# Delta stage: lanes' products in two pairs of PSUM banks, state part and turned keys by halves in turn, part of the keys' gates on ScalarE

## The diff under test

Odd lanes' products go to the first two banks of `chain`, even lanes' stay in `wide`; the waits follow. TensorE and ScalarE take the state part and the turned keys half by half in turn. While `n2` is not full, ScalarE scales the turned keys out, in 16 operations a half, in the place of VectorE. VectorE moves `less_state` one lane ahead. At the stage's start the engines wait for less of the constants: the four projections come ahead of the four decays.

```diff
--- before.py
+++ after.py
@@ -607,7 +607,8 @@
         chain = ctx.enter_context(nc.psum_tensor("ps_chain", [P, L, W], F32))
         wide = ctx.enter_context(nc.psum_tensor("ps_wide", [P, 2 * W], F32))
         room = [ctx.enter_context(nc.psum_tensor(f"ps_room{k}", [P, W], F32)) for k in range(2)]
-        wide_kq = wide[:].rearrange("p (m j c) -> p m j c", m=M, j=2)
+        wide_kq = [a.rearrange("p (m j c) -> p m j c", m=M, j=2)
+                   for a in (wide[:], chain[:, 0:2].rearrange("p b c -> p (b c)"))]
         blocks_ps = wide[:].rearrange("p (u s) -> p u s", s=Q)
         solved = [chain[:, b].rearrange("p (m v) -> p m v", m=M) for b in range(L)]
         of_heads = chain[:].rearrange("p (k r) c -> p k r c", k=2)
@@ -672,6 +673,9 @@
 
         def mode_at(e, g):
             return e * PAIRS + g
+
+        def keys_on_act(n, k):
+            return not n.full
 
         def of_pair(tile, k, r):
             return tile[:].rearrange("p (k l r) g v -> p k r l g v", k=2, l=2)[:, k, r]
@@ -790,7 +794,12 @@
 
             def products(n, b):
 
-                take(wide_read, 0, q["am_ready"], nth(n.n, b))
+                if b % 2 == 0:
+                    take(wide_read, 0, q["am_ready"], nth(n.n, b))
+                elif b > 1:
+                    pe.wait_ge(q["am_ready"], nth(n.n, b - 2))
+                elif n.n > 1:
+                    pe.wait_ge(q["w_ready"], nth(n.n - 2, 1))
                 pe.wait_ge(q["kr_ready"], n.n * H + 2 * b + 2)
                 if n.full:
                     pe.wait_ge(q["qr_ready"], n.f * H + 2 * b + 2)
@@ -798,7 +807,7 @@
                 for g in range(PAIRS):
                     for e, r in QUADRANTS:
                         of_head = kq[n.n % 2][half(e), 2 * b + r, g]
-                        mm = nc.tensor.matmul(wide_kq[half(r), mode_at(e, g), 0:both, :], of_head[:, 0, :],
+                        mm = nc.tensor.matmul(wide_kq[b % 2][half(r), mode_at(e, g), 0:both, :], of_head[:, 0, :],
                                               of_head[:, 0:both, :], start=True, stop=True)
                 mm.then_inc(q["kkq_ps"], 1)
 
@@ -857,6 +866,7 @@
             def solve(m, k):
 
                 if k == 0:
+                    pe.wait_ge(q["am_ready"], nth(min(m.n + 1, NC * NR - 1), L - 1))
                     pe.wait_ge(q["joined_copied"], 2 * (m.n + 1))
                     pe.wait_ge(q["placed"], 4 * (m.n + 1))
                 if m.n > 0:
@@ -934,10 +944,11 @@
                                                       skip_group_check=True)
                 mm.then_inc(q["ds_ps"], 1)
 
-            pe.wait_ge(q["const_b"], 1)
             S0 = SUBS[0]
             for b in range(L):
                 project(0, 0, b)
+            pe.wait_ge(q["const_b"], 2)
+            for b in range(L):
                 log_decays(S0, b)
             for b in range(L):
                 products(S0, b)
@@ -967,12 +978,12 @@
                         add_keys(m, 1)
                     if m.full:
                         outputs(m)
-                    if n:
-                        keys_with_state(n, 0)
-                        keys_with_state(n, 1)
+                for k in range(2):
+                    if m and n:
+                        keys_with_state(n, k)
+                    if n2:
+                        turn_keys(n, k)
                 if n2:
-                    turn_keys(n, 0)
-                    turn_keys(n, 1)
                     for b in range(L):
                         products(n2, b)
                         if n2.full:
@@ -1067,10 +1078,26 @@
                         ins = nc.scalar.activation(part, part, ACT.Copy, scale=gates[n.n % 2][:, b, i:i + 1])
                 ins.then_inc(q["ks_scaled"], 1)
 
-            act.wait_ge(q["const_b"], 1)
+            def fading_keys(n, k):
+                if n.n > 0:
+                    act.wait_ge(q["ds_ps"], 2 * (n.n - 1) + 2)
+                act.wait_ge(gates_in[n.n % 2], gates_loaded(n))
+                act.wait_ge(q["kt_ps"], 2 * n.n + k + 1)
+                for e in range(2):
+                    for l in range(2):
+                        b = 2 * k + l
+                        for g in range(PAIRS):
+                            o = (l * PAIRS + g) * DK
+                            i = mode_at(e, g)
+                            own = nc.scalar.activation(kt[:, b, i, :], room[e][:, o:o + DK], ACT.Copy,
+                                                       scale=gates[n.n % 2][:, b, M + i:M + i + 1])
+                    own.then_inc(q["kt_ready"], 1)
+
             S0 = SUBS[0]
             for b in range(L):
                 copy_x(0, 0, b)
+            act.wait_ge(q["const_b"], 2)
+            for b in range(L):
                 decays(S0, b)
             for m, n, n2 in periods:
                 if n:
@@ -1095,9 +1122,12 @@
                         copy_state(m, 1)
                     if m.full:
                         scale_outputs(m)
-                    if n:
-                        for b in range(L):
-                            scale_state_part(n, b)
+                for k in range(2):
+                    if m and n:
+                        scale_state_part(n, 2 * k)
+                        scale_state_part(n, 2 * k + 1)
+                    if n2 and keys_on_act(n2, k):
+                        fading_keys(n, k)
                 if n2:
                     if n2.full:
                         for b in range(L):
@@ -1176,11 +1206,11 @@
         @block.vector
         def _(dve):
             dve.wait_ge(q["const_in"], 48)
-            nc.vector.tensor_copy(identb[:], decay[:, 0, 1:3].rearrange("p m c -> p (m c)"))
-            nc.vector.tensor_copy(laterb[:], decay[:, 0, 0, :])
             nc.vector.memset(until[0:KR], 1.0)
             nc.vector.tensor_copy(since[:].rearrange("k h m c -> k h (m c)"),
                                   times(decay[0:2 * KR, 1].rearrange("k m c -> k (m c)"), H)).then_inc(q["const_b"], 1)
+            nc.vector.tensor_copy(identb[:], decay[:, 0, 1:3].rearrange("p m c -> p (m c)"))
+            nc.vector.tensor_copy(laterb[:], decay[:, 0, 0, :]).then_inc(q["const_b"], 1)
 
             nc.vector.memset(inv_room[:], 0.0).then_inc(q["inv_start"], 1)
             dve.wait_ge(q["inv_start"], 1)
@@ -1195,7 +1225,7 @@
                 dve.wait_ge(q["decay_ready"], nth(n.n, b))
                 dve.wait_ge(q["kkq_ps"], nth(n.n, b))
                 both = 2 if n.full else 1
-                nc.vector.tensor_tensor(akq[n.n % 2][:, b, :, 0:both, :], wide_kq[:, :, 0:both, :],
+                nc.vector.tensor_tensor(akq[n.n % 2][:, b, :, 0:both, :], wide_kq[b % 2][:, :, 0:both, :],
                                         decay[:, b].unsqueeze(2).broadcast_to([P, M, both, R]),
                                         ALU.mult).then_inc(q["am_ready"], 1)
 
@@ -1312,12 +1342,14 @@
                     lower_blocks()
                 if n:
                     back_to_rows(n)
-                if n2:
-                    fading_keys(n, 0)
-                    fading_keys(n, 1)
+                for k in range(2):
+                    if n2 and not keys_on_act(n2, k):
+                        fading_keys(n, k)
+                if n and m:
+                    less_state(n, 0)
                 for b in range(L):
-                    if n and m:
-                        less_state(n, b)
+                    if n and m and b + 1 < L:
+                        less_state(n, b + 1)
                     if n2:
                         decayed_products(n2, b)
                         if n2.full:
```

## The computation

```python
def step(S, inp):
    q_t, k_t, v_t, b_g, b_beta = inp
    S = S * jnp.exp(b_g)[..., None, None]
    kv = jnp.einsum('mbhk,mbhkv->mbhv', k_t, S)
    dv = (v_t[None] - kv) * b_beta[..., None]
    S = S + k_t[..., :, None] * dv[..., None, :]
    o_t = jnp.einsum('mbhk,mbhkv->mbhv', q_t, S)
    return (S, o_t)
S0 = jnp.zeros((M, B, H, DK, DV), jnp.float32)
_, ys = jax.lax.scan(step, S0, (qt, kt, vt, gt, bt))
o = jnp.einsum('tmbhv,hm->bthv', ys, mode_w)
```

## Baseline

| | before |
|---|---|
| time, median of 3 runs | 1363.97 us (1363.3 to 1366.01) |
| profiled execution, its own time | 1365.94 us |
| its span, slowest core | 1364.1 us (cores 1350.3 to 1364.1) |
| mean granted TensorE clock, slowest core | 0.731 of full speed |
| busy: TensorE, VectorE, ScalarE, GpSimd | 945.7, 979.2, 622.8, 692.0 us |
| TensorE idle ahead of the products (L801) | 56.7 us, nearly all until VectorE's L1198 |
| VectorE idle ahead of the products' masking (L1198) | 61.8 us, nearly all until L801 |
| VectorE idle ahead of the keys' scaling (L1292) | 69.0 us, until TensorE's L816 |
| ScalarE, scaling of the state part (L1067) | 480 operations, 99.8 us busy |

### One profiled run, no edit

The page is one execution under the profiler, slowest core; times in us unless marked ns, Lnnn a source line. Parts: engine busy times, 40 slices in busy tenths (PEclk is TensorE's granted clock), DMA queues, the critical chain, the costliest instruction groups (busy, mean ns, idle before and its releaser), DMA issues. The chain is left out here.

```text
span 1364.1 us, 44698 instructions; the slowest of 8 cores (1350.3 to 1364.1 us)
## 1 busy us (share of the span) xinstructions
PE 945.7 (69%) x19886; PEld 750.5 (55%) x19886; DVE 979.2 (72%) x1369; ACT 622.8 (46%) x1224; POOL 692.0 (51%) x660
## 2 busy tenths in 40 slices
PE   1452608578779678877978887897877566866775
PEld 0121306466667557767867775785866423642453
DVE  6664298899889898786978879797784154635543
ACT  1343205465556554553654645365556243524441
POOL 3300725745636976757795675679620164117302
PEclk9675556776677777858777785776867787878876
DMA  3001000000000000000000000000000520000000
GB/s 75 0 31 40 8 3 5 6 6 5 6 7 3 6 4 6 8 5 8 6 10 8 8 8 5 9 5 11 9 3 7 157 70 0 1 1 0 0 1 10
DMA packets 42656, 19.10 MB, mean 14 GB/s; under 512 B 32806, under 2 KB 40272, under 8 KB 42464
## 3 DMA queue, kind: packets, MB, share of 16 engines
q1 hardware_dynamic: 41600, 15.88, 4.6%
q10 hardware_dynamic: 864, 0.36, 0.1%
HBM read 12.46 MB, written 3.77 MB: 12 GB/s over the span
## 5 line engine op out<-in xcount | busy, mean ns | idle before, releaser
L1120 POOL TENSOR_TENSOR delta_rotated<-delta_x,cs 128x512 f32<-128x512 f32 x208 | 279.9, 1368 | 234.4 <-ACT delta_x L994 218.4
L1152 POOL TENSOR_TENSOR delta_w<-delta_v,modew 128x512 f32<-128x512 f32 x64 | 84.1, 1343 | 162.5 <-PE ps_chain L870 162.5
L1123 POOL TENSOR_TENSOR delta_kq<-delta_rotated 128x256 f32<-128x256 f32 x208 | 158.0, 781 | 0.0
L801 PE MATMUL ps_wide<-delta_kq 64*64 64x128 f32 (+1 forms) x2048 | 96.6, 354 | 56.7 <-DVE delta_akq L1198 54.7
L1019 ACT ACTIVATE delta_akq<-delta_invt 32x1024 f32<-32x1024 f32 x64 | 130.2, 2035 | 1.2
L801 PEld LDWEIGHTS ps_wide<-delta_kq 64*64 64x64 f32 x2048 | 79.1, 201 | 71.7 <-DVE delta_akq L1198 69.1
L816 PE MATMUL ps_room<-turn,delta_kq 64*64 64x64 f32 x1920 | 47.7, 259 | 98.7 <-DVE delta_kt L1292 85.9
L1198 DVE TENSOR_TENSOR delta_akq<-ps_wide,delta_decay 128x1024 f32<-128x1024 f32 (+1 forms) x64 | 65.4, 1022 | 61.8 <-PE ps_wide L801 61.2
L870 PE MATMUL ps_chain<-delta_w,delta_akq 64*64 64x64 f32 x2048 | 94.3, 277 | 18.3 <-ACT delta_akq L1034 18.3
L870 PEld LDWEIGHTS ps_chain<-delta_w,delta_akq 64*64 64x64 f32 x2048 | 92.1, 190 | 25.7 <-ACT delta_akq L1034 25.7
L1067 ACT ACTIVATE ps_chain<-ps_chain,delta_gates 128x64 f32<-128x64 f32 x480 | 99.8, 401 | 2.8 <-PE ps_chain L853 2.4
(11 more groups left out here) (268 smaller groups left out, 2178.9 us busy)
## 6 DMA issues: line engine op xcount, KB each, us to landing
delta_since<-scratch_rows_s SPq DMA_DIRECT2D x128, 5.0 KB
kept_wqkv<-in_wqkv SPq DMA_DIRECT2D x2, 768.0 KB
wh<-in_Wh SPq DMA_DIRECT2D x10, 128.0 KB, 3.7
scratch_rows_s<-setup_rows SPq DMA_DIRECT2D x2, 640.0 KB
scratch_o_s<-delta_across SPq DMA_DIRECT2D x20, 64.0 KB, 2.5
scratch_gate_s<-setup_gate SPq DMA_DIRECT2D x2, 400.0 KB, 2.7
mix_oin<-scratch_o_s SPq DMA_DIRECT2D x1, 768.0 KB, 7.0
kept_w<-in_w SPq DMA_DIRECT2D x2, 341.0 KB
```

The source lines that it names most:

```text
L801: mm = nc.tensor.matmul(wide_kq[half(r), mode_at(e, g), 0:both, :], of_head[:, 0, :], of_head[:, 0:both, :], start=True, stop=True)
L1120: nc.gpsimd.tensor_tensor(rotated[r][:], x, cs[:, :, 2 * b + r], ALU.mult).then_inc(q["rot_product"], 1)
L1123: nc.gpsimd.tensor_tensor(kq[n.n % 2][:, 2 * b + r, :, j, :], rotated[r][:, 0], rotated[r][:, 1], ALU.add).then_inc(done, 1)
L1152: nc.gpsimd.tensor_tensor(w_[b][:], times(v_[:, b, :], M), over(modew[:, b * M:(b + 1) * M], DV), ALU.mult).then_inc(q["vm_ready"], 1)
```

## Forecast, written ahead of the run

VectorE and TensorE were taken to limit the delta stage in turn, VectorE early, with waits for TensorE in full periods. Gains of 10, 24 and 24 us sum to 58, taken as 50: 1314 us, range 1296 to 1336.

## Measured

Faster: a run takes 4.7% less time than it did.

| | before | after |
|---|---|---|
| time, median | 1364.99 us (1363.3 to 1367.33, 4 runs) | 1300.62 us (1298.37 to 1301.41, 4 runs) |
| ratio after to before | | 0.9525, 95% interval 0.9504 to 0.9545 |
| span of the slowest core | 1364.1 us | 1299.6 us |
| mean granted TensorE clock, slowest core | 0.731 | 0.760 |
| VectorE idle ahead of the keys' scaling | 69.0 us (60 operations) | 34.1 us (40 operations) |

A forecast was written before the change was run, and what follows sets the result against it.

The forecast's parts named there:

- The start: Start of the delta stage: projections freed from VectorE's cast run while rows load, so transposes start near 154 to 156; 10 us gained.
- The early periods: Five periods: ScalarE's state part and keys take about 13.3 us, VectorE's scalings, wait and lane gaps go; together 24 us.
- a period with a projection ahead of the solve: One of the five early periods: TensorE becomes the limit there and perhaps 2 us of gain remain, against 5.5 to 7.
- The full periods: Ten periods: 1.2 us from half the state part leaving the keys' path, 1.5 from two bank pairs; 24 us in all.
- The term for the halves: Full periods: half of the state part leaves VectorE's wait for the turned keys and fills TensorE's wait; 1.2 us a period.
- The deduction of 8 us for GpSimd, the queries' rotation and the clock: Whole kernel: these three meet some of the 58 us summed gain, so 50 us was taken.
- the 58 of the sum: Whole kernel: the start's 10 us, the early periods' 24 and the full periods' 24 added, before any deduction.

## Afterwards

### Why the prediction was right, and where it was off

The forecast was 1314 us (1296 to 1336) for a measured 1300.6: it became faster as forecast and the time lies in the range; the likeliest value was 13 us too high. The main cause of the gain is the second pair of PSUM banks for the lanes' products: with all lanes in one pair again the kernel took 1334.3 us instead of 1299.1, and with the two pairs alone added to the kernel before it was already 25.4 us faster. The keys' scaling on ScalarE comes next: with it back on VectorE the kernel took 1322.6 us.

**The start, forecast 10 us: right.** The step was that the projections don't need VectorE's cast and can run while the rows are loaded. VectorE's first block transposes came 10.8 us earlier; with the old start put back alone they came 7.9 us later again and the kernel took 9.4 us more than after. The rest belongs to the pairs, which also shorten the first four products (with the pairs alone the transposes start 2.6 us earlier).

**The early periods (in which the next step makes no outputs), forecast 24 us: right in sum (25.1), partly by luck.** The step was that ScalarE needs about 13.3 us for state part and keys and that VectorE is rid of its two scalings of keys, the wait between them and the gaps between lanes. ScalarE took 13.2 us. VectorE's tails, the stretches from the end of an inversion to the next block transposes, fell by 31.4 us in sum, more than forecast, and the inversions took 6.4 us of that back. With the keys' scaling back on VectorE in these periods the kernel took 23.5 us more; the two pairs of banks alone, added to the kernel before, cut the early tails by 10.8 us. One piece missed: a period with a projection ahead of the solve was to keep only 2 us because TensorE would become the limit. Two early periods have such a projection; averaged over the cores they kept 6.5 and 4.5 us, and VectorE waited for nothing ahead of their tails. The least, 2.6 us, was kept by the last early period, where the inversion grew from 33.6 to 37.8 us.

**The full periods (in which the next step makes outputs), forecast 24 us, measured 28.7: right in size, wrong in its parts.** The step said 1.2 us a period from taking the halves in turn and 1.5 from the pairs, because with two pairs VectorE's work alone sets the lanes. That mechanism held: VectorE's idle time ahead of its maskings fell from 23.4 to 0.4 us over the ten full tails. Its size was too small: the tail fell by 2.5 us a period (16.5 to 14.0). The forecast priced a lane at 2.6 us, the sum of the single lengths of masking, queries and state part. In the trace of after such instructions in a row start 1.13, 0.60 and 0.60 us apart, 2.33 us a lane. Over four lanes that makes 1.0 us, the difference between 1.5 and 2.5.

The term for the halves failed. When TensorE and ScalarE took both halves of the state part first and the keys after them again, the ten full periods took 1.2 us more altogether, not 12. VectorE's wait ahead of the keys' scaling did grow, by 10.2 us, but its inversions got 6.9 and its tails 2.1 us shorter. The kernel took 7.4 us more, nearly all of it in the early periods, and 5.6 of that in their inversions; why these grew was not tested. So VectorE's wait of 37.5 us in the full periods was no reserve: it and the inversions together took 422.0 us before and 417.8 after, while the inversions grew by 19.8.

**The deduction of 8 us for GpSimd, the queries' rotation and the clock failed: the three parts together gave 64.6 us, more than the 58 of the sum.** The clock did not fall, it rose: the granted mean of the slowest core went from 0.731 to 0.760; what that is worth in time no run parts from the rest. GpSimd did take: the inversions grew by 26.2 us in sum (572.1 to 598.3), all but 0.5 us of it in VectorE's operations on two inputs. But 19.5 us of this fell in four of the full periods, in which VectorE's wait of 4.9 us each went away at the same time. Why the inversions grew just there stays open. With GpSimd's multiplications in the rotation cut to a quarter, the inversions fell by 74 us, the waits rose by 28 and the kernel was 30.7 us faster, so in periods that VectorE limits this sharing is a real price. The queries' rotation was not measured by itself.

The pairs save by overlap: TensorE makes one lane's products while VectorE masks the lane before, so VectorE never waits for them. TensorE's speed isn't needed for that. In after, the full tails whose products took 1.8 us or more on average took 14.0 us and those whose products took under 1.2 us 13.9. With one pair the speed does count: when TensorE's gaps were filled with matmuls that nothing reads, most products took 1.10 instead of 1.98 us, the kernel took 1315.8 us instead of 1334.3, and the full tails summed to 156.6 us instead of 176.9, still 16.4 more than the 140.2 of after. One part was not measured by itself: the one-lane shift of the state part, which the second pair needs for its banks. With it and one pair the full tails are 12.1 us longer than in before, so not all of the 35.2 us between one pair and two need be the pairs' own.

### What to carry to other kernels

Look at the gaps of about a microsecond between two engines that serve each other in turn: a second buffer there removes the turn-taking. Price the stretch then at the work of the engine that sets it, with the distance from start to start that its instructions have in a row and not with the sum of their lengths. The other engine's speed counts only while there is one buffer. Idle time ahead of a step is a reserve only if nothing else fills it; here a slower inversion filled it first. Before crediting a reordering on one engine with the wait that it shortens, ask which engine ends the period once the wait is gone.

### What the runs showed of the hardware

**TensorE at two speeds within one period.** The same 32 matmuls of 64x128 took 1.10 us or 1.98 us. The granted clock of before was 0.50 from 644 to 649 us, that is 1.2 of 2.4 GHz throughout, where TensorE had waited 1.0 to 1.4 us ahead of each of the last three lanes. With one pair and the gaps filled it was 1.00 from 600.9 to 605 us and 0.72 from 605 to 611. The Trainium skill ("TensorE: Matmul & The Clock Gate", What's actually happening) says that the throttled clock is the default and that activity releases the throttle; the runs agree, to the point that 720 useless matmuls made the kernel with one pair of banks 18.5 us faster.

**VectorE held up by GpSimd.** From the timeline of after, VectorE's multiplication and the GpSimd instructions at the same time:

```profile
554.06 4.12 DVE L1254 TENSOR_TENSOR delta_terms<-delta_blk,delta_inv 128x4 f32<-128x4 f32 x1
```

```profile
554.32 2.48 POOL L1150 TENSOR_TENSOR delta_rotated<-delta_x,cs 128x512 f32<-128x512 f32 x2
...
556.76 1.39 POOL L1153 TENSOR_TENSOR delta_kq<-delta_rotated 128x256 f32<-128x256 f32 x2
```

An operation on four elements a partition takes 4.12 us, where it takes 0.17 with GpSimd idle (in the last period of before). It ends at 558.18, GpSimd's group at 558.15: it got through when GpSimd stopped, not between two of its instructions. The Trainium skill ("SBUF — State Buffer", SBUF: two separate sides) has a port pair that a VectorE instruction with two SBUF inputs and a GpSimd instruction that reads SBUF lock against each other: whichever starts first holds it for its whole instruction, and the other is blocked. The trace agrees as to who is touched (multiplications yes, reductions no, 951 ns on average before, after and with the short rotation). Had VectorE got the pair at the end of one GpSimd instruction, it would have waited for one of them; here it waited for four in a row.

**A table load moved onto the path.** With all copies ahead of all exponentials, ScalarE loads its table at 144.78 us for 1.28 us, behind the rows' arrival, and TensorE then waits 0.93 us for the first decays; in before the load ran at 138.58, while the rows were still on their way.
